# An adaLN block with linear attention and an FP4 feed-forward: gate and up weights unpacked during attention and reloaded from DRAM, first block's input made as one more half

## The chip, the core and the metric

The kernel is one program on one core of a Trainium2 chip. TensorE multiplies matrices, VectorE and ScalarE work element by element, GpSimd (POOL) does the same more slowly, and SyncE issues most transfers. The metric is the device time of one execution in microseconds; the median of several runs counts.

## What is computed

The input x has 4 batches of 1024 tokens with 512 features. Six modulation rows per batch come from a small product of c and wmod. The core of the reference:

```python
h = _layernorm(x) * (1 + ca) + sa
Q, K, V = heads(h @ wq.T + bq), heads(h @ wk.T + bk), heads(h @ wv.T + bv)   # 16 heads of 32
Q, K = elu(Q) + 1, elu(K) + 1
KV = einsum('bhsd,bhse->bhde', K, V)
out = einsum('bhsd,bhde->bhse', Q, KV) / (einsum('bhsd,bhd->bhs', Q, K.sum(-2))[..., None] + 1e-8)
x = x + ga * (out @ wo.T + bo)
h = _layernorm(x) * (1 + cb) + sb
w_gu, w_down = dequant_fp4(gate_up), dequant_fp4(down)      # 8 codes in an int32, fp16 scale per 128
gate, up = split(h @ w_gu.T)                                # 1408 each
y = (silu(gate) * up) @ w_down.T
x = x + gb * y / sqrt(mean(y * y) + 1e-6)
```

## The kernel before

**Precision.** Nearly every product is split: a value is held as a high part and a low part in fp32r, and `split_matmul` (L108) makes three products of 128x128 by 128x512 (high high, high low, low high). For gate and up the weight is an exact FP4 value, so two products are enough. The weight's scale is applied afterwards, when the result is added up in `acc`.

**Attention.** Each batch is worked in two halves of 512 tokens (`j` = 0, 1), a half in four tiles of 128 tokens (`t`). `rounds` (L291) pipelines batches: while batch b makes K, V and Q, batch e = b - 1 makes its output. A tile on TensorE is `project_kv` (L905): a matmul of `ones_rows` and `bk_rows` that puts the K bias into bank `prod[0]` (L939), 12 matmuls for K and 12 for V. K's bank is read by ScalarE, relu and exp (`take_kv`, L439), then by VectorE (`take_k`, L610); TensorE waits for `k_ready` before it writes the next tile's K there. Behind the four tiles come `project_q`, the transposes of the next half's x (`turn_x`) with ScalarE's `modulate` and VectorE's `split_h`, and the output products of batch e (`times_m`), taken by VectorE's `take_o`. The last batch's output is made by `leave` (L1107 on TensorE, L819 on VectorE), with nothing beside it but the start of the feed-forward part: `then["start"]` transposes block 0's input, ScalarE normalizes and modulates it, and VectorE unpacks words 0 and 1.

**Feed-forward.** There are eight blocks of 512 tokens, each with 11 chunks `f` of 128 hidden features. Per chunk TensorE makes 16 gate and up matmuls (four groups `g`, two banks each) and 12 down matmuls for the chunk two before (`LAG` = 2, so in block 0 the chunks 0 and 1 have none). ScalarE takes group 0 from the bank (L1410), VectorE the six others (L1520). In chunks 4 to 7 TensorE transposes the next block's input into `part[0]`, and ScalarE's `modulate` (L1354) reads it twice, into `h_hi` and `h_full`, before TensorE may use that bank again.

**Weights.** They stay in SBUF after block 0. In block 0 SyncE loads the packed words of chunk f + 2 (`load_words`, eight issues that put the same words on eight groups of partitions), VectorE shifts and masks them at the end of chunk f (`unpack`, L1445), 1536 columns: 1024 of gate and up and 512 of down. Of these ScalarE makes `gu_w` (L1341), GpSimd `down_full` (L1296), ScalarE the high part of `down_w` (L1344) and GpSimd the low part. On ScalarE all this is `expand(f + 1)` and stands ahead of `modulate` in chunk f:

```python
                if first and f + 1 < FC:
                    expand(f + 1)
                if not last and TURN_AT <= f < TURN_AT + KC:
                    modulate(n + 1, f - TURN_AT, 0, 1 - par)
```

All engines run their instructions in the order written; semaphores join them.

## Time and profile before

| | us |
|---|---|
| median of 3 runs (1129.81 to 1130.51) | 1130.44 |
| profiled execution, its own time | 1132.19 |
| its span, first to last instruction | 1130.5 |
| TensorE busy, 93% of the span | 1053.6 |
| VectorE busy, 73% | 822.5 |
| ScalarE busy, 46% | 522.6 |
| GpSimd busy, 20% | 228.2 |

Times of instructions are from the one profiled execution. Its span is 1.7 us shorter than its own device time. The mean granted clock of TensorE is 0.979 of full speed. A matmul's duration in the trace overlaps the next one's; what counts for TensorE is the distance from one start to the next. A stretch in which VectorE or another engine waits costs nothing as long as TensorE goes on.

### The profile page before, as it was taken

How to read it: one execution, taken by the hardware profiler on the slowest of the kernel's cores; microseconds unless marked ns; L12 is line 12 of the kernel's file. 1: busy time of each engine (PE TensorE's matmuls, PEld its weight loads, DVE VectorE, ACT ScalarE, POOL GpSimd, SP SyncE). 2: the span in 40 equal slices, each digit the busy share in tenths (PEclk: the TensorE clock that was granted, in tenths of full speed). 3: DMA queues.
4: the chain of work that ended last, by engine and by line, in shares of the span. 5: the costliest groups of instructions: out<-in, count | busy, mean ns of one | idle time of the engine just before them, and what ended most of it. 6: DMA issues, size and time to landing. Idle time of an engine off the chain costs nothing. (4 is left out here: it accounts for less than half of the span.)

```text
span 1130.5 us, 16740 instructions
## 1 busy us (share of the span) xinstructions
PE 1053.6 (93%) x5732; PEld 823.0 (73%) x5732; DVE 822.5 (73%) x1534; ACT 522.6 (46%) x846; POOL 228.2 (20%) x194
## 2 busy tenths in 40 slices
PE   4998899999999999778899999999999999999994
PEld 3756678877887786555677787787877877878883
DVE  5452676767576748988787887877878878878785
ACT  4434442515242422526456546556365564654532
POOL 0000010300120012305341141221322312313122
PEclk9999999999999999889899999999999999999998
DMA  9203201202111015338441012021030210200203
GB/s 364 118 2 113 84 1 38 87 36 80 63 56 43 33 51 139 119 100 153 76 117 38 1 46 77 2 85 38 2 122 1 81 41 1 85 1 4 82 0 122
DMA packets 23068, 76.34 MB, mean 68 GB/s; under 512 B 5573, under 2 KB 6981, under 8 KB 17482
## 3 DMA queue, kind: packets, MB, share of 16 engines
q1 hardware_dynamic: 20152, 60.68, 18.0%
q10 hardware_dynamic: 1826, 7.30, 1.6%
q0 software_dynamic: 1008, 7.34, 1.5%
q8 instruction: 41, 0.67, 0.3%
q14 instruction: 41, 0.34, 0.1%
HBM read 58.46 MB, written 16.86 MB: 67 GB/s over the span
## 5 line engine op out<-in xcount | busy, mean ns | idle before, releaser
L1520 DVE SCALAR_TENSOR_TENSOR acc<-bank,scale,acc 128x512 f32<-128x512 f32 x528 | 369.3, 744 | 114.7 <-PE bank L111 101.5
L111 PE MATMUL bank<-h_hi,gu_w 128*128 128x512 f32 x704 | 285.3, 405 | 13.3 <-ACT h_full L1360 8.1
L111 PE MATMUL bank<-h_lo,gu_w 128*128 128x512 f32 x704 | 278.9, 396 | 0.0
L111 PE MATMUL bank<-down_w,hid_hi 128*128 128x512 f32 x704 | 220.2, 394 | 2.8 <-POOL hid_lo L1327 2.7
L1327 POOL TENSOR_TENSOR hid_lo<-gate,hid_hi 128x512 fp32r<-128x512 f32 x88 | 114.1, 1296 | 389.3 <-ACT hid_hi L1384 389.3
L111 PEld LDWEIGHTS bank<-h_hi,gu_w 128*128 128x128 f32 x704 | 133.7, 190 | 54.3 <-ACT h_full L1360 18.3
L111 PEld LDWEIGHTS bank<-down_w,hid_hi 128*128 128x128 f32 x704 | 132.7, 189 | 35.2 <-issue 3.3
L111 PEld LDWEIGHTS bank<-h_lo,gu_w 128*128 128x128 f32 x704 | 133.7, 190 | 27.0
L111 PE MATMUL bank<-down_w,hid_lo 128*128 128x512 f32 x352 | 137.9, 392 | 0.0
L1384 ACT ACTIVATE hid_hi<-gate 128x512 fp32r<-128x512 f32 x88 | 55.7, 633 | 154.9 <-DVE gate L1503 152.3
L1410 ACT ACTIVATE acc<-bank,scale 128x512 f32<-128x512 f32 x176 | 111.0, 683 | 20.1 <-DVE x L679 13.4
L1379 ACT ACTIVATE gate<-acc 128x512 f32<-128x512 f32 x88 | 55.6, 631 | 107.5 <-DVE acc L1520 106.0
L398 POOL TENSOR_TENSOR x<-x,ga_bo 128x512 f32<-128x512 f32 x32 | 43.1, 1378 | 254.4 <-DVE x L578 218.2
L444 ACT ACTIVATE k_sb<-bank 128x512 f32<-128x512 f32 x32 | 19.2, 599 | 148.7 <-PE bank L111 148.7
L614 DVE SCALAR_TENSOR_TENSOR k_sb<-bank,k_sb 128x512 f32<-128x512 f32 x32 | 22.1, 691 | 83.1 <-ACT k_sb L446 83.1
L111 PEld LDWEIGHTS bank<-down_w,hid_lo 128*128 128x128 f32 x352 | 66.6, 189 | 14.5
L1503 DVE TENSOR_TENSOR gate<-gate,acc 128x512 f32<-128x512 f32 x88 | 60.0, 681 | 0.0
L111 PE MATMUL bank<-m_hi,qn_hi 128*128 128x512 f32 x128 | 52.6, 411 | 3.2 <-DVE qn_lo L669 1.7
L111 PE MATMUL bank<-wv_hi,h_hi 128*128 128x512 f32 x128 | 51.1, 399 | 2.0 <-DVE wv_lo L730 2.0
L622 DVE TENSOR_TENSOR q_sb<-q_exp,q_sb 128x512 f32<-128x512 f32 x32 | 27.1, 847 | 33.5 <-ACT q_sb L465 33.3
L111 PE MATMUL bank<-h_hi,wq_hi 128*128 128x512 f32 x128 | 51.4, 401 | 0.0
L111 PE MATMUL bank<-wk_hi,h_hi 128*128 128x512 f32 x128 | 50.9, 397 | 0.2
(156 smaller groups left out, 1672.2 us busy)
## 6 DMA issues: line engine op xcount, KB each, us to landing
raw<-in_gu_down_words SPq DMA_DIRECT2D x88, 96.0 KB, 3.7
x_in<-x_after_attention SPq DMA_DIRECT2D x8, 1028.0 KB, 4.8
x_res<-x_after_attention SPq DMA_DIRECT2D x8, 1028.0 KB, 6.2
x_in<-in_x SPq DMA_DIRECT2D x8, 1024.0 KB, 5.3
x<-in_x SPq DMA_DIRECT2D x8, 1024.0 KB, 5.3
out<-o_sb POOLq DMA_DIRECT2D x7, 1024.0 KB, 9.3
x_after_attention<-x ACTq DMA_DIRECT2D x5, 1028.0 KB, 5.9
wmod_sb<-in_wmod SPq DMA_DIRECT2D x4, 1024.0 KB, 20.4
```

The lines of the kernel that those rows point to most:

```text
L111: last = nc.tensor.matmul(out, stationary, moving, start=start_first and i == 0, stop=stop_last and i == len(parts) - 1)
L398: last = nc.gpsimd.tensor_tensor(x2[j][:, t, 0:D], x2[j][:, t, 0:D], ga_bo[:], ALU.add)
L444: nc.scalar.activation(k_sb[t][:], prod[0][:], ACT.Relu, scale=-1.0).then_inc(k_relu_ready, 1)
L614: nc.vector.scalar_tensor_tensor(k_sb[t][:], prod[0][:], 0.0, k_sb[t][:], ALU.max, ALU.add).then_inc(k_ready, 1)
L622: nc.vector.tensor_tensor(q_sb[j][:, k, :], q_exp[k % 2][:], q_sb[j][:, k, :], ALU.add).then_inc(q_ready, 1)
L1327: nc.gpsimd.tensor_tensor(hid_lo[s][:], gate[s][:], hid_hi[s][:].bitcast(F32), ALU.subtract).then_inc(hid_ready, 1)
L1379: nc.scalar.activation(gate[s][:], acc[s][0][:], ACT.Silu).then_inc(silu_ready, 1)
L1384: nc.scalar.activation(hid_hi[s][:], gate[s][:], ACT.Copy).then_inc(hid_hi_ready, 1)
L1410: nc.scalar.activation(acc[s][u][:], part[u][:], ACT.Identity, scale=scale[:, u, f, 0:1]).then_inc(acc_first, 1)
L1503: nc.vector.tensor_tensor(gate[s][:], gate[s][:], acc[s][1][:], ALU.mult).then_inc(prod_ready, 1)
L1520: nc.vector.scalar_tensor_tensor(acc[s][u][:], part[(2 * g + u) % 4][:], scale[:, u, f, g:g + 1], acc[s][u][:], ALU.mult, ALU.add).then_in ...
```

## The change

Gate and up are unpacked in the attention loop. Their words make 22 units of 512 columns. A unit has a place, given by batch, half and tile (`UNIT_TILES`): VectorE shifts and masks it, ScalarE converts it to its value in place, and SyncE saves it in a DRAM tensor and loads the unit after the next one. There are two buffers. When the last K, V and Q products of attention no longer read the attention weights, SyncE loads the values chunk by chunk into `gu_w`, which lies on the same memory. The feed-forward's `unpack` and `expand` handle the 512 columns of down alone. The words are laid out eight times in DRAM, so one issue loads all partitions.

Block 0's input becomes one more half of the attention loop: its load, normalize, transposes, modulate and split stand in the last half where another half's would. VectorE does its split with a cast and a subtraction.

To make room, the K bias is no longer a matmul: the rows of `bk` are loaded on all partitions, and VectorE adds them while it copies K out of the bank into `k_in` (`bias_k`). ScalarE and `take_k` read `k_in`, and TensorE waits for `k_biased` instead of `k_ready`. There are three `k_sb` and `v_sb` where there were four. `take_k` stands at the end of a tile's work on VectorE for tiles 0 to 2, and `make_m` is spread 0 / 1, 2 / 3 over the tiles 1, 2, 3 instead of 0 / 1 / 2, 3.

The words of down 2 are no longer loaded together with x of block 1, but behind the last two stores of x2. The order of tensors in SBUF changes too.

```diff
+    gu_values_dram = nc.dram_tensor("gate_up_values", (FC, P, GU), F32).ap()
...
+    k_in = sb("k_in", [P, D])
+    k_sb = [sb(f"k_sb{i}", [P, D]) for i in range(3)]
+    v_sb = [sb(f"v_sb{i}", [P, HEADS, VW]) for i in range(3)]
+    words = [sb(f"words{i}", [P, D], I32) for i in range(2)]
...
+    UNIT_TILES = {(0, 0): (2, 3), (0, 1): (0, 1, 2, 3), (1, 0): (0, 3), (1, 1): (0, 1, 2, 3), (2, 0): (0, 3),
+                  (2, 1): (0, 1, 2, 3), (3, 0): (0, 3), (3, 1): (0, 1)}
+    unit_at = {}
+    for half, tiles in UNIT_TILES.items():
+        for t in tiles:
+            unit_at[half + (t,)] = len(unit_at)
...
+        def load_unit(u):
+
+            if u >= 2:
+                sp.wait_ge(values_saved[u % 2], 16 * (u // 2))
+            source = words_dram[u // 2, :, u % 2 * D:(u % 2 + 1) * D]
+            sp.dma_start(words[u % 2][:], source).then_inc(words_loaded[u % 2], 16)
+
+        def save_unit(u):
+
+            sp.wait_ge(values_ready, u + 1)
+            sp.dma_start(gu_values_dram[u // 2, :, u % 2 * D:(u % 2 + 1) * D],
+                         words[u % 2][:].bitcast(F32)).then_inc(values_saved[u % 2], 16)
+            if u + 2 < 2 * FC:
+                load_unit(u + 2)
...
+        for t in UNIT_TILES[0, 0]:
+            save_unit(unit_at[0, 0, t])
...
-            if b > 0:
-                load_x2(b - 1, 1)
+            for t in UNIT_TILES[b, 0] if b > 0 else ():
+                if t == 3:
+                    load_x2(b - 1, 1)
+                save_unit(unit_at[b, 0, t])
             if b + 1 < BATCH:
                 load_x(b + 1, 1)
                 load_mod(b + 1)
-            load_x2(b, 0)
-            load_ga(b)
-        then["start"]()
+            else:
+                then["load_first"]()
+            for t in UNIT_TILES[b, 1]:
+                if t == 3:
+                    load_x2(b, 0)
+                    load_ga(b)
+                save_unit(unit_at[b, 1, t])
+        load_x2(BATCH - 1, 0)
+        load_ga(BATCH - 1)
+        then["load_weights"]()
...
-            act.wait_ge(k_product, n + 1)
-            wait(act, kv_tile, n - 3)
-
-            nc.scalar.activation(k_sb[t][:], prod[0][:], ACT.Relu, scale=-1.0).then_inc(k_relu_ready, 1)
+            act.wait_ge(k_biased, n + 1)
+            wait(act, kv_tile, b * NT + j * TT + (0, -2, -1, 1)[t])
+
+            nc.scalar.activation(k_sb[t % 3][:], k_in[:], ACT.Relu, scale=-1.0).then_inc(k_relu_ready, 1)
             act.wait_ge(k_relu_ready, n + 1)
-            nc.scalar.activation(k_sb[t][:], k_sb[t][:], ACT.Exp, scale=-1.0).then_inc(k_exp_ready, 1)
+            nc.scalar.activation(k_sb[t % 3][:], k_sb[t % 3][:], ACT.Exp, scale=-1.0).then_inc(k_exp_ready, 1)
             act.wait_ge(v_product, n + 1)
...
+        def values(u):
+
+            act.wait_ge(words_masked, u + 1)
+            half = words[u % 2][:].bitcast(F16).rearrange("p (n two) -> p n two", two=2)[:, :, 1]
+            nc.scalar.activation(words[u % 2][:].bitcast(F32), half, ACT.Copy, scale=FP4_SCALE).then_inc(values_ready, 1)
...
-        act.dma_start(bk_raw[:], bk).then_inc(bk_loaded, 16)
+        act.dma_start(bk_all[:], bk.squeeze(0).partition_broadcast(P)).then_inc(bk_loaded, 16)
...
+                        if (b, j, t) in unit_at:
+                            values(unit_at[b, j, t])
...
+        def bias_k(b, j, t):
+
+            n = b * NT + j * TT + t
+            dve.wait_ge(k_product, n + 1)
+            wait(dve, k_ready, n)
+            if (b, j, t) == (0, 0, 0):
+                dve.wait_ge(bk_loaded, 16)
+            nc.vector.tensor_tensor(k_in[:], prod[0][:], bk_all[:], ALU.add).then_inc(k_biased, 1)
...
+        def unpack_unit(u):
+
+            if u == 0:
+                dve.wait_ge(shifts_loaded, 16)
+            dve.wait_ge(words_loaded[u % 2], 16 * (u // 2 + 1))
+            r = words[u % 2][:]
+            nc.vector.tensor_scalar(r, r, shift_sb[:, 0:1], 3, ALU.logical_shift_left,
+                                    ALU.arith_shift_right).then_inc(words_shifted, 1)
+            dve.wait_ge(words_shifted, u + 1)
+            nc.vector.tensor_scalar(r, r, HALF_BITS, None, ALU.bitwise_and).then_inc(words_masked, 1)
+
...
-                    take_k(b, j, t)
+                    bias_k(b, j, t)
+                    if (b, j, t) in unit_at:
+                        unpack_unit(unit_at[b, j, t])
+                    if t == 3:
+                        take_k(b, j, t)
...
+                    if t < 3:
+                        take_k(b, j, t)
...
+                            split_h(*following(b, j), c) if next_in else then["split_first"](c)
...
-                pe.wait_ge(k_ready, n)
+                pe.wait_ge(k_biased, n)
...
-            nc.tensor.matmul(prod[0][:], ones_rows[:], bk_rows[:], start=True, stop=False)
...
-                    if next_in and k == 2:
+                    if k == 2:
                         for c in range(2):
-                            turn_x(*following(b, j), c)
...
-            wait(sp, gu_ready, f - 1)
             wait(sp, down_full_ready, f - 1)
-            for s in range(NIB):
-                sp.dma_start(raw[f % 2][s * WPG:(s + 1) * WPG, :], words[f]).then_inc(words_loaded[f % 2], 16)
+            sp.dma_start(raw[f % 2][:], words[f, :, GU:GU + D]).then_inc(words_loaded[f % 2], 16)
...
+        def load_first():
+
+            sp.wait_ge(att["turned"], BATCH * JB * KC)
             sp.wait_ge(att["x2_stored"][0], 32)
             load_in(0, 0)
-            sp.dma_start(shift_sb[:], shifts).then_inc(scales_loaded, 16)
-            sp.dma_start(scale16[:], gu_scales).then_inc(scales_loaded, 16)
+
+        def load_weights():
+
+            for u in range(2):
+                sp.wait_ge(att["values_saved"][u], 16 * FC)
+            for f in range(FC):
+                if f == 0:
+                    sp.wait_ge(att["k_product"], BATCH * JB * TT)
+                if f == 4:
+                    sp.wait_ge(att["v_product"], BATCH * JB * TT)
+                if f == 8:
+                    sp.wait_ge(att["q_product"], BATCH * JB * KC)
+                sp.dma_start(gu_w[:, f, :, :, :].rearrange("p g u n -> p (g u n)").bitcast(F32),
+                             gu_values_dram[f]).then_inc(gu_loaded[f], 16)
+            sp.wait_ge(att["q_ready"], BATCH * JB * KC)
+            sp.wait_ge(att["k_biased"], BATCH * JB * TT)
+            sp.wait_ge(att["kv_ready"], BATCH * KC)
...
-            act.wait_ge(masked, f + 1)
-            half = raw[f % 2][:].bitcast(F16).rearrange("p (n two) -> p n two", two=2)[:, :, 1]
-            nc.scalar.activation(gu_w[:, f, :, :, :].rearrange("p g u n -> p (g u n)"), half[:, 0:GU],
-                                 ACT.Copy, scale=FP4_SCALE).then_inc(gu_ready, 1)
             act.wait_ge(down_full_ready, f + 1)
+            if f == 0:
+                act.wait_ge(att["m_product"], BATCH * KC)
+                act.wait_ge(att["ga_bo_ready"], BATCH + 1)
+            if f == 2:
+                act.wait_ge(att["x2_ready"], BATCH * JB)
...
+        def modulate_first(c):
+            act.wait_ge(turned, c + 1)
+            if c == 0:
+                act.wait_ge(mod_loaded, 16)
+            if c < 2:
+                act.wait_ge(att["h_ready"], BATCH * JB * KC)
+            wait(act, h_ready, c - 1)
+            nc.scalar.activation(h_full[c % 2][:], part[FIRST_TURNS[c]][:], ACT.Identity,
+                                 bias=mod_now[:, 2 * KC + c:2 * KC + c + 1],
+                                 scale=mod_now[:, 3 * KC + c:3 * KC + c + 1]).then_inc(h_full_ready, 1)
...
+        def split_first(c):
+
+            dve.wait_ge(h_full_ready, c + 1)
+            if c == 0:
+                dve.wait_ge(att["kv_tile"], BATCH * JB * TT)
+                for u in range(2):
+                    dve.wait_ge(att["values_saved"][u], 16 * FC)
+            nc.vector.tensor_copy(h_hi[0][:, c, :], h_full[c % 2][:]).then_inc(h_hi_ready, 1)
+            dve.wait_ge(h_hi_ready, c + 1)
+            nc.vector.tensor_tensor(h_lo[0][:, c, :], h_full[c % 2][:], h_hi[0][:, c, :].bitcast(F32),
+                                    ALU.subtract).then_inc(h_ready, 1)
...
-                    pe.wait_ge(gu_ready, f + 1)
+                    pe.wait_ge(gu_loaded[f], 16)
...
-        "gu_down_words": np.concatenate([gu, down], axis=2),
+        "gu_down_words": np.tile(np.concatenate([gu, down], axis=2), (1, NIB, 1)),
```

## Rows read from the trace of the kernel before

**Rows 1.** Busy time by engine and stage, granted TensorE clock, DMA share and GB/s.
```profile
core 0: us, PE busy (x) PEld busy (x) DVE busy (x) ACT busy (x) POOL busy (x), PEclk, DMA share, GB/s
0.00:124.50 124.50, 100.03 (x685) 73.36 (x685) 55.07 (x133) 56.83 (x83) 0.62 (x13) 0.96 0.35 136
124.50:445.60 321.10, 316.43 (x2276) 250.27 (x2277) 218.07 (x476) 117.62 (x185) 42.41 (x32) 1.00 0.17 59
445.60:498.80 53.20, 40.17 (x197) 26.52 (x196) 47.15 (x102) 17.71 (x26) 9.72 (x7) 0.87 0.40 117
498.80:591.00 92.20, 77.42 (x304) 58.35 (x303) 75.89 (x120) 52.29 (x77) 37.90 (x29) 0.93 0.57 117
591.00:665.10 74.10, 74.01 (x324) 58.53 (x323) 58.51 (x97) 39.90 (x68) 17.02 (x14) 1.00 0.04 15
546.40:549.60 3.20, 3.20 (x9) 2.52 (x8) 1.82 (x3) 0.00 (x0) 0.97 (x1) 0.50 0.98 132
```

**Rows 2.** The same view for the two halves of batch 2.
```profile
236.24:292.64 56.40, 55.16 (x389) 42.88 (x388) 38.67 (x84) 20.51 (x32) 0.00 (x0) 1.00 0.16 57
292.64:343.43 50.79, 50.79 (x377) 41.05 (x376) 34.68 (x75) 20.52 (x32) 11.84 (x9) 1.00 0.13 48
```

**Rows 3.** Timeline of TensorE in a packed stretch: start us, duration us, instruction.
```profile
396.66 0.39 PE L939 MATMUL bank<-bk_rows,ones_rows 128*128 128x512 f32 x1
396.89 0.39 PE L111 MATMUL bank<-wk_hi,h_hi 128*128 128x512 f32 x1
```

**Rows 4.** Groups by line: count, busy us, mean ns, idle before and its releasers.
```profile
L398 POOL TENSOR_TENSOR x<-x,ga_bo 128x512 f32<-128x512 f32 x32 | 43.1, 1378 | 254.4 <-DVE x L578 218.2 <-DMA x<-in_x 26.2 <-DVE pair L564 9.7
...
L939 PE MATMUL bank<-bk_rows,ones_rows 128*128 128x512 f32 x32 | 15.7, 491 | 6.3 <-DVE k_sb L614 4.1 <-DVE q_sb L622 2.2
...
L587 DVE CAST h_hi<-h_full 128x512 fp32r<-128x512 f32 x32 | 13.4, 419 | 6.6 <-PE bank L111 5.1 <-ACT h_full L435 1.4
...
L1450 DVE TENSOR_SCALAR raw<-raw,shift_sb 128x1536 int32<-128x1536 int32 x11 | 11.1, 1012 | 1.1 <-DMA down_scale<-in_down_scales 1.1
L645 DVE TENSOR_TENSOR full<-bank,ga_all 128x512 f32<-128x512 f32 x16 | 11.0, 685 | 0.3 <-PE bank L902 0.2
L1453 DVE TENSOR_SCALAR raw<-raw 128x1536 int32<-128x1536 int32 x11 | 10.6, 961 | 0.4
```

**Rows 5.** Timelines of VectorE and TensorE in the attention loop, idle time before in brackets.
```profile
91.11 2.47 DVE L571 BATCH_NORM_STATS2 stats<-x_in 128x6 f32<-128x512 f32 x4 [4.75 <-DMA x_in<-in_x]
...
252.38 0.69 DVE L614 SCALAR_TENSOR_TENSOR k_sb<-bank,k_sb 128x512 f32<-128x512 f32 x1 [2.62 <-ACT k_sb L446]
...
260.71 0.69 DVE L614 SCALAR_TENSOR_TENSOR k_sb<-bank,k_sb 128x512 f32<-128x512 f32 x1 [2.98 <-ACT k_sb L446]
...
263.84 0.50 PE L984 MATMUL bank<-recip_diag,sel_rows 128*128 128x512 f32 x1 [1.22 <-DVE full L645]
```

**Rows 6.** Timeline of TensorE at the end of attention.
```profile
470.94 1.47 PE L1566 MATMUL bank<-const_sb,xn 128*128 128x128 f32 x12
...
493.20 0.50 PE L111 MATMUL bank<-m_hi,qn_hi 128*128 128x512 f32 x1 [1.50 <-DVE x L679]
```

**Rows 7.** Timelines of VectorE and SyncE at the first block's start; a DMA issue group.
```profile
502.69 1.23 DVE L97 TENSOR_TENSOR rsqrt_work<-rsqrt_work 128x4 f32<-128x4 f32 x1
...
505.14 0.34 SPq L308 DMA_DIRECT2D x_after_attention<-x  x1
...
down_scale<-in_down_scales SPq DMA_DIRECT2D x11, 128.0 KB, 4.2
```

**Rows 8.** Timelines of TensorE, GpSimd and ScalarE at the first block's chunks 4 to 7.
```profile
534.96 0.50 PE L111 MATMUL bank<-h_hi,gu_w 128*128 128x512 f32 x1 [2.08 <-ACT h_full L1360]
545.55 0.50 PE L111 MATMUL bank<-h_hi,gu_w 128*128 128x512 f32 x1 [1.81 <-ACT h_full L1360]
...
567.28 0.50 PE L111 MATMUL bank<-h_hi,gu_w 128*128 128x512 f32 x1 [2.22 <-ACT h_full L1360]
...
541.94 1.55 POOL L1296 TENSOR_TENSOR down_full<-raw,down_scale 128x512 f32<-128x512 f16 x1 [5.15 <-DVE raw L1453]
...
543.53 0.63 ACT L1344 ACTIVATE down_w<-down_full 128x512 fp32r<-128x512 f32 x1 [0.57 <-POOL down_full L1296]
544.73 0.77 ACT L1360 ACTIVATE h_full<-bank,mod_now_b 128x512 f32<-128x512 f32 x1
```

More of the change, by code:

```diff
@@ L839, in leave @@
                 if j == 0:
-                    then["take_scales"]()
                     reciprocal(e, 1)
@@ L1121, in leave @@
                     times_m(None, e, j, t)
-                    if j == 0 and t == 1:
-                        then["start"]()
         def emit(b, e, more):
@@ L1170, in mlp @@
     hid_lo = [sb(f"hid_lo{i}", [P, TOK], F32R) for i in range(2)]
-    sum_sq = sb("sum_sq", [P, TT])
-    work = [sb(f"rms_work{i}", [P, TT])[:] for i in range(3)]
-    rms = sb("rms", [P, TT])
+    raw = [sb(f"raw{i}", [P, D], I32) for i in range(2)]
+    down_full = sb("down_full", [P, D])
+    down_w = sb("down_w", [P, FC, 2, D], F32R)
     h1 = (sb("h2_hi1", [P, KC, TOK], F32R), sb("h2_lo1", [P, KC, TOK], F32R))
@@ L1440, in finish @@
                 take_y(NB - 1, t)
-        return dict(start=start, blocks=lambda: pairs(act, emit, finish))
+        return dict(start=start, normalize=normalize, modulate=modulate_first,
+                    blocks=lambda: pairs(act, emit, finish))
     def vector(dve):
         def unpack(f):
-            dve.wait_ge(words_loaded[f % 2], 16 * (NIB + 1) * (f // 2 + 1))
+            dve.wait_ge(words_loaded[f % 2], 32 * (f // 2 + 1))
             r = raw[f % 2][:]
```

204 lines of the change are left out of this document (103 added, 101 removed).

## The prediction

> **What bounds the kernel now.** I read the page first (TensorE is busy 93% of the span, VectorE 73%), then cut the span into stages to see where that 93% is not reached [rows 1]. From 124.5 to 445.6 us (attention) and from 591.0 us on (feed-forward blocks 1 to 7) TensorE has hardly a gap. In three places it has: attention of the first batch (100.0 of 124.5 us), the end of attention, 445.6 to 498.8 (40.2 of 53.2 us at clock 0.87), and the first feed-forward block, 498.8 to 591.0 (77.4 of 92.2 us at 0.93). Block 0 takes 92.2 us where block 1 takes 74.1, though it has 24 matmuls fewer (no down products at its first two chunks; 24 x 0.23 = 5.5 us by the spacing in [rows 3]). So at best block 0 could give back 92.2 - 68.6 = 23.6 us. Then I followed the stalls: in block 0 the long ones sit at chunks 4 to 7, where the next block's transposes are made.
>
> **Attention loop, what leaves.** One 512-column bias matmul (L939) stands in each of 32 tiles; in the packed stretch the next matmul starts 0.23 us later [rows 3], 7.4 us in all. The second halves of a batch are packed (50.79 of 50.79 us) and must give all of it [rows 2].
>
> **Attention loop, what comes.** VectorE gets 32 bias additions. It has none now; nearest is L645, PSUM plus SBUF, 128x512, 0.69 us (bound from below the cast at 0.42). I take 0.69. It also gets 22 unpackings of two tensor_scalars on 512 columns: nearest in kind are L1450 and L1453 at 1.01 and 0.96 us for 1536 columns, nearest in size the cast L587 at 0.42 us for 512; a third of the former gives 0.66 a pair, two casts 0.84, two slow instructions 1.38 [rows 4]. I take 0.84. A loaded second half then has 34.7 + 4 x 0.69 + 4 x 0.84 = 40.8 us of VectorE in some 50, a first half 38.7 + 2.8 + 1.7 = 43.2 in 55 [rows 2]. On average it fits; what counts is lateness. TensorE now waits for the bias addition (before: ScalarE relu and exp, then L614), and between a K product and the next tile it has 12 V matmuls, 12 x 0.23 = 2.7 us. By the order of VectorE's work the worst place is tile 2 to 3 of a first half (two make_m, the reciprocal, take_k): about 9 us of work against tiles 8.3 us apart there (252.38 to 260.71 [rows 5]), so lateness of 1.3 us at most, hidden by the 2.7. ScalarE gets 22 copies of 512 columns, 0.63 each as L1344 [rows 8], 14 us, beside 20.5 us of work per half [rows 2]: hidden. If these covers were gone, the additions would cost 32 x 0.69 + 22 x 0.84 = 40.6 us.
>
> Some waits change. TensorE stood 4.1 us in all for take_k ahead of the bias matmul [rows 4], at three tiles up to the first of batch 1. At two of them K and V of the tile before end together, so the whole chain relu, exp, take_k is exposed; the addition alone is shorter by relu and exp, so about 1.1 us comes back at each. The first is lost again: statistics waits for an x load until 91.11 [rows 5], and in the new order take_k and the next bias addition stand behind it, so tile 2 starts some 0.6 us later than now. The 1.22 us wait at 263.84 for make_m's fourth product [rows 5], one in each of three batches, shrinks by 0.5 us, since one make_m moves to the tile before. Sum of the loop: first batch -0.3 (its end hangs on that load), first half of batch 1 -0.9 - 1.1 - 0.5, the two other such halves -1.4 each, three second halves -0.9 each: -8.3 us; I call the parts in the first batch uncertain by 1.5. Start-up: the K bias is now loaded as 256 KB rows beside the loads that gate the start; at the stage's mean of 136 GB/s [rows 1] such a load is 1.9 us, at least nothing if it fits between the others; I take +0.5.
>
> **Transfers.** 22 loads and 22 saves of 256 KB and 11 loads of 512 KB. In the loop the DMA share is 0.17 [rows 1]. A unit's way (unpack, ScalarE, save, load of the unit after next) is about 10 us in which two tiles, some 13 us, pass: hidden. The last 11 loads (5.8 MB) may start from about 420 us and the first reader comes at about 489: at the 117 GB/s of the end stage [rows 1] they take 49 us and the first has landed after 4.5; every chunk gives 6 us more time. Hidden.
>
> **End of attention.** The first block's transposes, normalize and modulate move into the last half. There TensorE pays 16 transposes, about 2.1 us (12 take 1.47 at 470.94 [rows 6]), and VectorE four casts and four subtractions; take_o, which stands right behind finish_kv there, is pushed by them, and the last times_m waits about 0.5 us: +2.6. Behind it the end stage is paced by VectorE (47.2 of 53.2 us [rows 1]). It loses two of three parts of the first unpack (1.92 to 0.84 [rows 4]), scales and splits, so scale_q of the second half comes 1.8 us earlier; the unpack before the wait at 493.20 gives 1.1 more of that wait of 1.50 [rows 6]. -2.9.
>
> **Block 0.** Its start is still held by the last normalization, which ends just before the store at 505.14 [rows 7]; unchanged. Chunks 0 to 3: the unpack shrinks by 1.1 us each time and VectorE drops from some 6.5 us a chunk to 5.4, below TensorE's 28 x 0.23 = 6.4. But words 2 used to be loaded long before; now their load stands behind the last x store, which is issued at 505.14; with 4.2 us to landing [rows 7] they come at about 510.5, 1.5 us after VectorE wants them. Net over chunks 0 to 3: -1.0.
>
> Chunks 4 to 7 are the crux. gu_w's own conversion goes, but the chain stays: VectorE unpacks the next words at the end of a chunk, GpSimd makes down_full (541.94, 1.55 us), ScalarE makes down_w (543.53), then modulate writes h_hi and h_full (0.77), and only then may TensorE reuse the bank: 534.96, 545.55 and so on to 567.28, after waits of about 2 us [rows 8]. The cycle is 32.32 / 3 = 10.77. Its unpack gives 1.1; the half clock after the stall (0.50 from 546.4 to 549.6 [rows 1]) made the nine matmuls behind it cost 1.1 us more. Worked at full clock: 2.4 (matmuls to the last part) + 1.35 (two acc) + 0.84 (unpack) + 1.5 (GpSimd) + 0.7 (down_w with its wait) + 1.5 (modulate) = 8.3 us. TensorE's own work in such a chunk is 7.3, by block 1: (74.1 - 7 x 6.4) / 4, so a gap of 1.0 stays; a gap of 1.22 left the half's clock at 1.00 [rows 2, 5], so I take 8.3; bounds 7.3 and 9.7 (half clock stays). Three cycles: 3 x (10.77 - 8.3) = 7.4; 1.0 more ahead of the first wait and 0.7 behind the last: -9.1. Chunks 8 to 10: -0.6. Block 0: -10.7.
>
> **Sum.** -8.3 + 0.5 + 2.6 - 2.9 - 10.7 = -18.8 us, against the profiled execution's 1132.2 (span 1130.5): 1113.4; against the median 1130.4, 1.8 lower, **1111.6**.
>
> **Rivals.** (1) Block 0 runs packed: chunks 4 to 7 at 7.3 us and words 2 in time: 4 x 1.0 + 1.3 = 5.3 less, 1106.3. For it: the chain misses TensorE's own pace by only 1.0. Against: nothing is taken out of it but the unpack. 14%. (2) VectorE late in the loaded halves: GpSimd adds to x in 1.38 us pieces [rows 4], four in a row, while take_k now reads two SBUF tensors and unpack runs there. A small tensor_tensor of 0.16 us took 1.23 at 502.69 [rows 7] while GpSimd was subtracting. If that hits each of six halves with 1 us beyond the slack, +6: 1117.6. 20%. The Trainium skill, "SBUF — State Buffer", calls the port pair of VectorE and GpSimd an exclusive lock for a whole instruction, for VectorE's two-port modes and two-SBUF inputs, which speaks against moving such work into attention; by it the six halves give 1117.6, without it 1111.6, and the trace agrees with it in the 1.23 us. (3) Slower: VectorE becomes the bound of attention. It decides once a bias addition is over 2.7 us late at most tiles; all 40.6 us of added work on the path: 1111.6 + 40.6 = 1152. Average load speaks against it (43 of 55). 4%. (4) The change doesn't act: SyncE, in order, holds the gu_w loads behind a late wait, up to where words 2 go (505.14, 8 us earlier by then), and block 0 starts 3 to 4.5 us behind that, at 500 to 502 instead of 490: 1122. Against: their named waits are products and saves of the last half, all over before 445.6. 3%. Forecast: 59%.
>
> **Range.** Forecast's own: 1108 to 1115 (cycle 7.3 to 9.7 on four chunks is -4.0 and +5.6 at the ends; first batch 1.5). With rivals 1 and 2: 1105 to 1119. 0.2% of the time (2.3 us) is what a measurement here can tell from no change. Faster 0.93, same 0.02, slower 0.05.
>
> **What the profile after would show.** No L939; TensorE packed in the second halves, each about 49.9 us; k additions starting within 1.3 us of the K product; no wait on gu_loaded; first gate_up about 8 us earlier; the chunk times 8.3 with waits of about 1 us still ended by ScalarE's h_full, clock 1.00; blocks 1 to 7 unchanged at 74.1. Waits on k_biased in the loaded halves, or block 0 above 85 us, would make it wrong.

## The result, and the profile after

The changed kernel takes 1125.3 us (median of 10 runs, 1123.0 to 1128.9), the kernel before 1131.5 beside it. The ratio is 0.9943 (95% interval 0.9923 to 0.9962): faster, but by 6 us and not by 19. The profiled execution took 1125.39 us, its span is 1123.7; before it was 1130.5. So 6.8 us of span were gained where the forecast had 18.8, and 12.0 us have to be found.

Windows of the stages (first batch, rest of attention, end, block 0, block 1) and the two halves of batch 2; columns as in [rows 1]. The end begins with the first matmul of the denominators, block 0 with ScalarE's first product, and a block ends with ScalarE's first silu of the next one:

```profile
0.00:126.56 126.56, 99.58 (x676) 72.30 (x677) 64.11 (x151) 58.64 (x86) 0.57 (x12) 0.95 0.44 161
126.56:448.06 321.50, 315.11 (x2272) 247.43 (x2273) 257.31 (x542) 131.93 (x209) 45.00 (x32) 1.00 0.29 103
448.06:499.27 51.21, 38.54 (x181) 25.23 (x182) 43.50 (x98) 8.13 (x14) 9.39 (x7) 0.87 0.22 83
499.27:588.20 88.93, 77.89 (x325) 59.80 (x324) 74.71 (x126) 45.20 (x71) 39.92 (x30) 0.96 0.25 79
588.20:662.80 74.60, 74.21 (x326) 58.84 (x325) 59.83 (x99) 40.16 (x68) 17.69 (x14) 1.00 0.05 15
...
233.10:288.80 55.70, 54.38 (x385) 42.11 (x385) 44.46 (x100) 21.46 (x34) 0.00 (x0) 1.00 0.22 77
288.80:339.50 50.70, 50.58 (x374) 40.23 (x373) 40.82 (x78) 22.83 (x36) 12.74 (x9) 1.00 0.26 89
```

[rows 1] cut the last three stages at other events, so its 92.20 and 74.10 us must not be set against these. The kernel before, cut as above:

```profile
446.66:499.83 53.17, 40.58 (x197) 26.97 (x198) 47.12 (x103) 17.71 (x27) 9.72 (x7) 0.87 0.38 113
499.83:596.64 96.81, 82.03 (x325) 62.09 (x324) 79.14 (x126) 54.88 (x81) 39.17 (x30) 0.93 0.54 112
596.64:671.20 74.56, 74.47 (x327) 59.00 (x326) 59.88 (x99) 40.20 (x69) 17.76 (x15) 1.00 0.04 15
```

The second half of batch 2 has lost its four bias matmuls and is still 50.7 us long (50.79 in [rows 2]). To see where time went I cut both traces at the same events: the first K matmul of each half, the first matmul of the end (denominators), the first product that ScalarE takes up in block 0, and the twelve ScalarE silu instructions from there.

| stretch | before | after | change | forecast | missed by |
|---|---|---|---|---|---|
| start, to the first K matmul | 24.68 | 26.18 | +1.5 | +0.5 | 1.0 |
| batch 0, two halves | 100.13 | 100.38 | +0.2 | -0.3 | 0.5 |
| batch 1, two halves | 57.69 + 50.79 | 56.30 + 50.28 | -1.9 | -3.4 | 1.5 |
| batch 2, and first half of batch 3 | 56.41 + 50.78 + 56.41 | 55.67 + 50.65 + 55.67 | -1.6 | -3.7 | 2.1 |
| last half | 49.77 | 52.93 | +3.2 | +1.7 | 1.5 |
| end of attention | 53.17 | 51.21 | -2.0 | -2.9 | 0.9 |
| block 0, chunks 0 to 3 | 29.28 | 30.04 | +0.8 | -1.0 | 1.8 |
| block 0, chunks 4 to 7 | 41.34 | 32.98 | -8.4 | -9.1 | 0.7 |
| block 0, the rest | 26.19 | 25.88 | -0.3 | -0.6 | 0.3 |
| blocks 1 to 7 | 518.46 | 520.20 | +1.7 | 0 | 1.7 |

No single place carries the miss. 7.5 of the 12.0 us are gone before block 0: its first gate and up matmul comes at 498.26 where the kernel before had 498.82, and the prediction wanted it about 8 us earlier. The crux itself came out: the cycle of the turn chunks is 8.34 us (forecast 8.3) with waits of 1.2 us ended by h_full, and the clock there is 1.00. TensorE's timeline after, against [rows 8]:

```profile
534.09 0.50 PE L114 MATMUL bank<-h_hi,gu_w 128*128 128x512 f32 x1 [1.23 <-ACT h_full L1442]
542.43 0.50 PE L114 MATMUL bank<-h_hi,gu_w 128*128 128x512 f32 x1 [1.18 <-ACT h_full L1442]
550.77 0.50 PE L114 MATMUL bank<-h_hi,gu_w 128*128 128x512 f32 x1 [1.19 <-ACT h_full L1442]
```

Four other things stand out. First, a K/V product in a packed stretch. In the packed halves its matmuls started 0.229 us apart before (mean of the 92 distances between them in each half); now they start 0.233 apart. (Behind a run of small matmuls the second start comes 0.34 us after the first; before, the bias matmul stood in that place.)

```profile
201.64 0.51 PE L114 MATMUL bank<-wk_hi,h_hi 128*128 128x512 f32 x1
201.98 0.39 PE L114 MATMUL bank<-wk_lo,h_hi 128*128 128x512 f32 x1
...
204.08 0.40 PE L114 MATMUL bank<-wk_lo,h_hi 128*128 128x512 f32 x1
204.31 0.39 PE L114 MATMUL bank<-wk_hi,h_lo 128*128 128x512 f32 x1
```

Second, the end of attention: a TensorE wait of 3.31 us, GpSimd's additions, and VectorE beside them.

```profile
474.94 0.50 PE L114 MATMUL bank<-m_hi,qn_hi 128*128 128x512 f32 x1 [3.31 <-DVE x L739]
...
467.72 1.51 DVE L1539 TENSOR_SCALAR raw<-raw,shift_sb 128x512 int32<-128x512 int32 x1
469.26 1.20 DVE L1542 TENSOR_SCALAR raw<-raw 128x512 int32<-128x512 int32 x1
...
464.41 5.77 POOL L448 TENSOR_TENSOR x<-x,ga_bo 128x512 f32<-128x512 f32 x4 [30.26 <-DMA x<-in_x]
```

The wait stands where the kernel before did its transposes (470.94, [rows 6]). The two unpack instructions, a third as long in columns as before, take 1.51 and 1.20 us; undisturbed, the first of them takes 0.49 in the next listing. In the kernel before GpSimd's additions were over when the unpack came, and it took its usual time:

```profile
460.74 5.97 POOL L398 TENSOR_TENSOR x<-x,ga_bo 128x512 f32<-128x512 f32 x4 [26.21 <-DMA x<-in_x]
467.19 1.01 DVE L1450 TENSOR_SCALAR raw<-raw,shift_sb 128x1536 int32<-128x1536 int32 x1
```

 Third, words 2 in block 0, and fourth, batch 0:

```profile
510.92 0.49 DVE L1539 TENSOR_SCALAR raw<-raw,shift_sb 128x512 int32<-128x512 int32 x1 [2.33 <-DMA down_scale<-in_down_scales]
...
91.94 2.47 DVE L622 BATCH_NORM_STATS2 stats<-x_in 128x6 f32<-128x512 f32 x4 [5.05 <-DMA x_in<-in_x]
94.33 0.67 DVE L674 SCALAR_TENSOR_TENSOR k_sb<-k_in,k_sb 128x512 f32<-128x512 f32 x1
95.11 0.69 DVE L668 TENSOR_TENSOR k_in<-bank,bk_all 128x512 f32<-128x512 f32 x1
...
95.86 0.80 PE L114 MATMUL bank<-wk_hi,h_hi 128*128 128x512 f32 x1 [3.90 <-DVE k_in L668]
```

TensorE waits 3.90 us for the second bias addition, which stands behind take_k, which stands behind statistics, which waits for an x load.

### The profile page after: what moved, and what is told of

The parts are those of the page before. It is cut to its first block and busy times, and to the rows that moved or that the text cites. A ratio compares the mean times of both kernels' runs of the same rounds, so it can differ in the third digit from the quotient of the medians.

```text
span 1123.7 us, 16766 instructions
## 1 busy us (share of the span) xinstructions
PE 1046.7 (93%) x5700; PEld 814.3 (72%) x5700; DVE 862.0 (77%) x1611; ACT 519.6 (46%) x850; POOL 231.1 (21%) x193
## 5 line engine op out<-in xcount | busy, mean ns | idle before, releaser
L114 PE MATMUL bank<-down_w,hid_hi 128*128 128x512 f32 x704 | 217.4, 390 | 2.0 <-POOL hid_lo L1406 2.0
L494 ACT ACTIVATE k_sb<-k_in 128x512 f32<-128x512 f32 x32 | 20.2, 633 | 165.9 <-DVE k_in L668 165.8
L448 POOL TENSOR_TENSOR x<-x,ga_bo 128x512 f32<-128x512 f32 x32 | 45.5, 1450 | 248.4 <-DVE x L629 208.0
L1604 DVE TENSOR_TENSOR gate<-gate,acc 128x512 f32<-128x512 f32 x88 | 65.0, 739 | 0.0
L114 PE MATMUL bank<-wk_hi,h_hi 128*128 128x512 f32 x128 | 54.9, 429 | 6.5 <-DVE k_in L668 4.1
L114 PE MATMUL bank<-wk_hi,h_lo 128*128 128x512 f32 x128 | 51.5, 402 | 0.0
```

The lines of the kernel that those rows point to most:

```text
L114: last = nc.tensor.matmul(out, stationary, moving, start=start_first and i == 0, stop=stop_last and i == len(parts) - 1)
L448: last = nc.gpsimd.tensor_tensor(x2[j][:, t, 0:D], x2[j][:, t, 0:D], ga_bo[:], ALU.add)
L494: nc.scalar.activation(k_sb[t % 3][:], k_in[:], ACT.Relu, scale=-1.0).then_inc(k_relu_ready, 1)
L1604: nc.vector.tensor_tensor(gate[s][:], gate[s][:], acc[s][1][:], ALU.mult).then_inc(prod_ready, 1)
```

## Experiments

Times are medians; the kernel before ran beside each (1129.9 to 1132.7 us), so a ratio says more than a time.

### The bias alone, the placement alone, the unpacking left out

The first is the kernel before with the bias addition of the change (the rows of bk loaded on all partitions, k_in, and take_k behind VectorE's other work of a tile) and nothing else of it:

```diff
-            nc.tensor.matmul(prod[0][:], ones_rows[:], bk_rows[:], start=True, stop=False)
+            nc.vector.tensor_tensor(k_in[:], prod[0][:], bk_all[:], ALU.add).then_inc(k_biased, 1)
```

> The kernel before with one part of the change alone: the bias matmul of each K/V tile goes and VectorE adds the bias into k_in (with take_k behind the other VectorE work of the tile, as in the changed kernel). No unpacking moves, the weights stay where they were in SBUF. Measured so far on the changed kernel: seven halves lose only 3.3 us where the forecast had 7.4, and its K and V matmuls start 0.233 us apart instead of 0.229. Theory P (the forecast's term is right, and something else in the change takes it back: placement or the unpacking): halves of 49.9 us where they were 50.79, K and V matmuls 0.229 us apart, the loop about 7.5 us shorter, start-up 0.5 to 1.5 us longer, 1124. Theory Q (removing the matmul is worth less than its spacing, because the first 512-column matmul behind small ones takes 0.34 us whoever it is, and the additions come late at the interleaved tiles): halves of about 50.2, the loop 3.5 us shorter, 1128.

Measured: 1128.3 us, ratio 0.9966 (0.9941 to 0.9990), K and V spacing 0.229. A window of its second half of batch 1:

```profile
182.94:232.80 49.86, 49.86 (x373) 40.31 (x372) 36.19 (x70) 20.65 (x32) 12.28 (x9) 1.00 0.20 70
```

49.86 us, packed: the forecast's term of 0.23 us a tile is right where TensorE is packed. In the first halves little comes out: 56.27 us in batch 2 (before 56.41), since there TensorE waits 0.78 and then 1.22 us for VectorE's make_m, where it waited 1.22 alone. The half at 338.93 took 57.82, at a clock of 0.97.

The second is the kernel before at the changed kernel's addresses:

```diff
-    weights = {n: (sb(f"{n}_hi", [P, KC, D], F32R), sb(f"{n}_lo", [P, KC, D], F32R)) for n in ("wq", "wk", "wv")}
+    sb("front_gap", [P, 160])
+    weights = {n: (sb(f"{n}_hi", [P, KC, D], F32R), sb(f"{n}_lo", [P, KC, D], F32R)) for n in ("wk", "wv", "wq")}
...
-    x_in = [sb(f"x_in{j}", [P, TT, D]) for j in range(JB)]
+    x_in = [sb("x_in0", [P, TT, D])]
+    sb("x_in_gap", [P, 8])
+    x_in.append(sb("x_in1", [P, TT, D]))
...
```

> The kernel before with nothing changed but the SBUF addresses of the attention tensors, which are set to those of the changed kernel (weights in the order wk, wv, wq, x_in halves 32 bytes apart, and so on). Theory L (placement makes the K and V matmuls of the changed kernel start 0.233 us apart instead of 0.229): spacing 0.233 here too, 24 x 0.004 x 32 = 3 us more in the loop, 1133.5. Theory N (the spacing comes from what the other engines or the DMA do beside it): spacing 0.229, halves of 50.79 as before, 1130.5.

Measured: 1132.3 us, ratio 1.0010 (0.9993 to 1.0026). The total can't tell it, the trace can: K and V spacing 0.233, and the same half at

```profile
182.99:234.13 51.14, 51.14 (x378) 41.03 (x377) 33.24 (x67) 20.53 (x32) 12.00 (x9) 1.00 0.19 68
```

51.14 us for the same instructions that took 50.79. Placement costs TensorE time.

The third leaves VectorE's and ScalarE's part of the units out:

```diff
-            nc.vector.tensor_scalar(r, r, shift_sb[:, 0:1], 3, ALU.logical_shift_left,
-                                    ALU.arith_shift_right).then_inc(words_shifted, 1)
...
-            nc.scalar.activation(words[u % 2][:].bitcast(F32), half, ACT.Copy, scale=FP4_SCALE).then_inc(values_ready, 1)
```

> The changed kernel, but VectorE's two tensor_scalars and ScalarE's conversion of each of the 22 units are left out, while the loads and saves of the units stay (they carry other finite data, so the gate and up weights of the feed-forward part are not the reference's). Theory C (the unpacking in attention disturbs TensorE, through the port VectorE shares with GpSimd and lateness): the halves get shorter by 0.4 us each, loop 3 us less, 1122. Theory L (placement): nothing but noise in the loop, K and V spacing still 0.233, 1125. If the DMA traffic of the units is what slows the matmuls, this run also stays at 0.233, and only the run with the bias alone tells them apart.

Measured: 1123.6 us, ratio 0.9927 (0.9903 to 0.9950). Spacing 0.233, second halves 50.22 and 50.22 (changed kernel 50.28 and 50.65), first halves of batches 2 and 3 55.67 and 55.66 (55.67 in both). Only the first half of batch 1 gains a little, 55.74 instead of 56.30: its wait for make_m is 1.31 us instead of 1.84. So the unpacking as such costs attention 0 to 0.6 us a half. That part of rival 2 of the prediction is not where the time went. The other part, additions and take_k coming late, was not taken out by itself, but the second half of batch 2 above shows no room for it: TensorE is busy 50.58 of 50.70 us.

### Which part of the placement

> The kernel before with the attention weights in another order in SBUF (wk, wv, wq for wq, wk, wv) and nothing else. The run with all attention addresses of the changed kernel had its K and V matmuls 0.233 us apart instead of 0.229. Theory W (it is the address of the moving weights wk and wv): 0.233 here, second halves of 51.1. Theory S (it is the address of the stationary h): 0.229, second halves of 50.8.

> The kernel before with a gap of 32 bytes ahead of h_hi, so that h_hi and h_lo and all behind them lie 32 bytes higher; in the changed kernel h_hi lies at an odd multiple of 32 bytes, in the kernel before at an even one. Theory S32 (the stationary h off a multiple of 64 bytes costs 0.004 us a matmul): spacing 0.233, second halves of 51.1. Theory W: 0.229 and 50.8.

> The kernel before with h_hi and h_lo placed behind k_sb and v_sb, about 16 KB higher, where the changed kernel has them, but at a multiple of 64 bytes. Theory F (the region of SBUF that h lies in, or its distance to the weights, counts): spacing 0.233 and second halves of 51.1. Theories W and S32: 0.229 and 50.8.

```diff
+    sb("h_gap", [P, 8])
     h_hi, h_lo = sb("h_hi", [P, KC, TOK], F32R), sb("h_lo", [P, KC, TOK], F32R)
```

One profile each; the diff is that of the second. The same half in the three, in this order, each from its own trace:

```profile
181.52:232.31 50.79, 50.79 (x378) 41.06 (x376) 33.34 (x67) 20.52 (x32) 11.99 (x9) 1.00 0.19 68
```

```profile
181.88:233.02 51.14, 51.14 (x377) 41.03 (x376) 33.29 (x67) 20.51 (x32) 11.99 (x9) 1.00 0.20 68
```

```profile
183.00:233.78 50.78, 50.78 (x377) 41.05 (x376) 33.25 (x67) 20.52 (x32) 11.99 (x9) 1.00 0.19 68
```

For the K and V matmuls order and region don't matter, 32 bytes do: the run with the gap alone, the diff above, reproduces the whole effect (spacing 0.233; 0.229 in the two others). In the changed kernel it is `x_in_gap`, 32 bytes, that puts h_hi and h_lo off a multiple of 64.

The next kernel is the changed one with a gap of 32 bytes ahead of h_hi and another ahead of h2_hi0:

```diff
+    sb("h_gap", [P, 8])
     h_hi, h_lo = sb("h_hi", [P, KC, TOK], F32R), sb("h_lo", [P, KC, TOK], F32R)
...
     h_full = [sb(f"h2_full{i}", [P, TOK]) for i in range(2)]
+    sb("h2_gap", [P, 8])
```

> The changed kernel with two gaps of 32 bytes, so that h_hi and h_lo of attention, and h, hid and down_w of the feed-forward part, all start at multiples of 64 bytes. Nothing else. A 32-byte gap ahead of h_hi alone made the second halves of the kernel before 51.14 us instead of 50.79. Theory S32 (a tensor 32 bytes off costs TensorE time): K and V matmuls 0.229 us apart, second halves 49.9, attention 2.5 to 3 us shorter; blocks 1 to 7 back from 520.2 to 518.5 us or less; 1125.3 less 4.5 is 1121. Rival: the longer blocks have another cause, so only attention gains: 1122.5.

Measured: 1121.3 us, ratio 0.9894 (0.9875 to 0.9913). K and V 0.228 apart (wq 0.229 where both kernels had 0.233), seven halves 366.5 us where the changed kernel needs 369.0, blocks 1 to 7 at 518.1 where it needs 520.2. In these blocks two things moved, and not the same way: the gate and up matmuls start 0.230 us apart instead of 0.233, the down matmuls 0.229 instead of 0.227. A first half of batch 2 or 3 is now 1.2 us shorter than before (forecast 1.4), a second half 0.6 (forecast 0.9; it waits 0.35 us for take_o).

### The start

```diff
-        act.dma_start(bk_all[:], bk.squeeze(0).partition_broadcast(P)).then_inc(bk_loaded, 16)
...
+        act.dma_start(bk_all[:], bk.squeeze(0).partition_broadcast(P)).then_inc(bk_loaded, 16)
         act.dma_start(bv_all[:], bv.partition_broadcast(P)).then_inc(late_loaded, 16)
```

> The changed kernel with the load of bk_all issued later, beside that of bv_all, and nothing else. Theory B (the 256 KB of bk_all stand in front of the x and wmod loads that gate the start): first K matmul at about 24.7 instead of 26.2, 1.5 us less. Rival V (the start varies by itself: another run with the same early load began at 24.5): the start anywhere between 24.5 and 26.2, no difference in the median beyond 0.5 us.

Measured: 1123.9 us, ratio 0.9938 (0.9914 to 0.9962), first K matmul at 23.54. One profile can't tell: with the early load the eight profiles taken begin at 24.5 to 26.4 (mean 25.8), and ten without it at 23.1 to 24.9 (mean 24.1). So the early load costs about 1.7 us on the mean; the start also varies by itself by 2, and two of the eight with it begin as early as those without.

### Words 2, weight loads, VectorE's order, and the input

```diff
             load_in(1, 0)
+            load_words(2)
...
-            for f in range(2, FC):
+            for f in range(3, FC):
```

> The changed kernel with the load of the down words of chunk 2 ahead of the last x store on SyncE's queue instead of behind it. The changed kernel's VectorE waits 2.33 us for them until 510.92. Theory W (that wait is on the path of the first chunks): the wait goes, first to fourth chunk end 2 to 2.3 us earlier, 1123. Rival: VectorE was not what TensorE waited for there, or the next load is late in its place: less than 0.7 us.

Measured: 1123.8 us, ratio 0.9922 (0.9907 to 0.9937). The same unpack now follows its predecessor without a wait, and chunks 0 to 3 take 27.6 us instead of 30.0. (This stage took 29.6 to 30.2 us in the seven profiles that load words 2 late, and 27.5 to 29.0 in the five that load them early. In this profile the end of attention was 1.7 us longer, so less shows in its total.)

```profile
508.75 2.06 DVE L1622 SCALAR_TENSOR_TENSOR acc<-bank,scale,acc 128x512 f32<-128x512 f32 x3
510.72 0.48 DVE L1540 TENSOR_SCALAR raw<-raw,shift_sb 128x512 int32<-128x512 int32 x1
```

Next, nine of the loads of gu_w go behind the last x load:

```diff
-            for f in range(FC):
...
+            for f in range(2):
+                load_values(f)
...
             load_in(1, 0)
+            for f in range(2, FC):
+                load_values(f)
```

> The changed kernel with nine of the eleven gate and up weight loads (f = 2 to 10) issued behind the last x load and the second x_in load, at about 459 instead of 422 to 435 us. Theory D (these 512 KB loads delay the x load at 457.64, so GpSimd's additions start at 464.41 and not near 462, and run beside VectorE's unpack, whose two instructions then take 1.51 and 1.20 us instead of 0.48 and 0.43): additions from about 462, wait of 3.31 us at 474.94 down to about 2, 1124. Rival: the x load waits for the store that is issued at 452.74 and not for the weights: nothing changes in the end stage.

Measured: 1125.8 us, ratio 0.9933 (0.9913 to 0.9952). GpSimd's additions start at 465.62, the wait is 3.34 us. My theory fell: the weight loads don't delay the x load. Counted from the start of the end, that load is issued 1.0 us later than in the kernel before (457.64 after 448.06, 455.26 after 446.66), and the additions start 2.3 us later; why was not found.

```diff
-                then["unpack"](j)
-                if j == 0:
-                    reciprocal(e, 1)
+                if j > 0:
+                    then["unpack"](j)
                 for t in range(TT):
                     marks[e, j] = take_o(None, e, j, t)
+                    if j == 0 and t == 0:
+                        reciprocal(e, 1)
+                    if j == 0 and t == 1:
+                        then["unpack"](j)
```

> The changed kernel with the order of VectorE in the end of attention changed: the first take_o stands ahead of the reciprocal, and the unpack of words 0 behind the second take_o, not ahead of both. Theory V (TensorE's wait of 3.31 us at 474.94 is VectorE's order: unpack under GpSimd's lock and the reciprocal stand ahead of take_o): the wait falls below 1 us and the end stage from 51.2 to about 49, 1123. Rival: the second half's reciprocal or spread is late instead, and the end stage keeps its 51 us.

Measured: 1122.7 us, ratio 0.9906 (0.9881 to 0.9932). The end, and VectorE there:

```profile
448.54:496.45 47.91, 36.83 (x181) 24.23 (x182) 41.08 (x98) 8.13 (x13) 9.10 (x7) 0.89 0.23 89
```

```profile
469.81 0.69 DVE L739 TENSOR_TENSOR x<-bank,x 128x512 f32<-128x512 f32 x1 [1.19 <-PE bank L114]
...
475.36 0.47 DVE L1542 TENSOR_SCALAR raw<-raw,shift_sb 128x512 int32<-128x512 int32 x1
475.86 0.43 DVE L1545 TENSOR_SCALAR raw<-raw 128x512 int32<-128x512 int32 x1
```

take_o starts at 469.81, and the 3.31 us wait is gone; the unpack, out of GpSimd's additions, is back at 0.47 and 0.43 us. The edit moves the reciprocal as well as the unpack, so the 3.3 us are not divided between the two: in the changed kernel the reciprocal's instructions also stood ahead of take_o, 470.38 to 474.28, and the last of them took 1.63 us beside a GpSimd product where it takes 0.69 here.

Last of the single ones, the first block's input back in the end of attention, where the kernel before had it:

```diff
-                            split_h(*following(b, j), c) if next_in else then["split_first"](c)
+                            split_h(*following(b, j), c)
...
                 for t in range(TT):
                     times_m(None, e, j, t)
+                    if j == 0 and t == 1:
+                        for c in range(KC):
+                            then["turn"](c)
```

> The changed kernel with one part undone: the first feed-forward block's transposes, normalize, modulate and split stand again in the end of attention, as they did before, and not in the last half. The forecast's terms: 2.6 us less in the last half, up to 1.8 us more at the end, 1124.5. Theory H (the transposes cost nothing where they were, since TensorE waited there for VectorE anyway: the changed kernel has a wait of 3.31 us at 474.94 in their place): last half about 3.4 us shorter (49.3 instead of 52.9), the end stage the same within 1 us, 1122.5.

Measured: 1122.0 us, ratio 0.9918 (0.9893 to 0.9944). Last half and end:

```profile
393.74:443.17 49.43, 48.99 (x361) 39.00 (x360) 35.38 (x77) 16.08 (x26) 12.37 (x9) 1.00 0.52 192
443.17:495.16 51.99, 41.47 (x197) 27.97 (x198) 46.22 (x106) 13.97 (x21) 9.60 (x7) 0.84 0.22 82
```

The last half is 3.5 us shorter, and the end lies within the 50.1 to 53.0 us that it takes with the changed code (below). Theory H held: the transposes ran in a wait; moved into a packed half they cost all they have.

### Together

> The changed kernel with five repairs together: placement at multiples of 64 bytes, late load of bk_all, words 2 ahead of the last x store, the first block's input in the end of attention again, and there take_o ahead of reciprocal and unpack (the four splits follow one take_o later). Alone they gave, by their traces: placement 4.0 (2.4 in seven halves and 2.1 in blocks 1 to 7, less noise), late load about 1.6, words 2.4, input 2.7, order 3 us. If the forecast's mechanism was right and these five were what took it back, they add up: 1125.3 - 12 to - 13.7 = 1112 to 1113.5, near the 1111.6 of the forecast. Rival: the repairs of the end stage overlap, since the transposes fill the wait that the new order removes, so input and order together give only 3: 1114.5.

> The five repairs without the fourth: the first block's input stays in the last half, as in the changed kernel. If the repairs add up: 2.7 us above the kernel with all five. If the end stage's two repairs overlap (the transposes then take TensorE time that is no longer a wait): the same as the kernel with all five within 1 us.

```diff
-                    if t == 0:
+                    late = (b, j) == (0, 1)
+                    if t == late:
                         if next_in:
                             for i in range(TT):
                                 statistics(*following(b, j), i)
```

> As the kernel with all five repairs, and in the second half of batch 0 VectorE's statistics of the next input stand behind the second bias addition instead of ahead of it. In the changed kernel TensorE waits 3.90 us at 95.86 for k_in, because take_k and the second addition stand behind statistics, which wait for an x load that lands at about 91 (1.81 and 1.39 us of waits before). Theory O (the order is what makes that wait): it falls below 2 us, 1.5 to 3 us less than the kernel with five. Rival: the statistics are late in their new place too and hold the third addition: no difference.

> The changed kernel with its input kept in the last half, the four repairs of the kernel without the fourth (placement, late bk_all, words 2 early, VectorE's order at the end of attention), and the statistics of batch 0's second half behind the second bias addition. The kernel with five repairs took 1114.91 us, with the statistics moved 1110.55, and without the fourth repair 1111.81. If the two gains are in different places (batch 0, and the last half with the end stage) they add up: 1111.8 - 3.4 = 1108.4. Rival: an earlier start of the later halves meets late x loads and gives some back: 1110.

The five repairs are placement, the late load of bk_all, words 2 early, VectorE's order in the end, and the input moved back.

| kernel | us | ratio to before (95%) | last half + end |
|---|---|---|---|
| five repairs | 1114.9 | 0.9854 (0.9830 to 0.9878) | 48.7 + 54.1 |
| without the input's move back | 1111.8 | 0.9830 (0.9806 to 0.9855) | 54.3 + 48.0 |
| five, statistics later | 1110.6 | 0.9805 (0.9780 to 0.9830) | 48.7 + 54.1 |
| best: without the move back, statistics later | 1105.6 | 0.9801 (0.9777 to 0.9825) | 52.3 + 47.6 |

The repairs of the end overlap, as the rival said: once VectorE's order is mended there is no wait for the transposes to hide in, and in this combination the splits even make TensorE wait 5.25 us for scale_q of the second half. With that order the change's own place for the input is at least as good: last half and end together take 102.3 us against 102.8, and 100.0 against 102.7 with the statistics later. The statistics behind the second bias addition turn the wait of 3.90 us into

```profile
92.62 0.46 PE L957 MATMUL bank<-v_sb,k_sb 128*32 128x33 f32 x32 [0.88 <-DVE k_sb L675]
93.41 0.50 PE L114 MATMUL bank<-wk_hi,h_hi 128*128 128x512 f32 x1 [0.34 <-DVE k_in L669]
```

and the second half of batch 0 and the first of batch 1 together go from 101.8 us (five repairs) to 98.4. The best kernel is 19.7 us faster than the changed one by the times and 20.1 by the spans (1103.6 and 1123.7), but 16 by the ratios (0.9801 and 0.9943), each to the kernel before beside it. By the ratios it can't be told from the five with the statistics later (0.9805). Some 3.5 us of the span stand in its first half, 50.2 us at a clock of 0.98 where the changed kernel had 53.8 at 0.94: that one ran at half clock from 32.9 to 36.3 and from 73.8 to 77.3 us, the best one nowhere in this half. The kernel without the move back has a first half of 50.2 us too, the two with it 54.7 and 54.2; no run shows why, and it should not be credited to the repairs.

## Why the prediction was wrong, by its steps

- **Direction** was right, size wrong: outside the range of 1105 to 1119. None of the rivals was the cause. Rival 2 priced VectorE's collisions with GpSimd at 6 us in the loaded halves; the run without the unpacking and the packed second halves show that they cost next to nothing there. The collision came in the end of attention instead, which no case named. Rivals 1, 3 and 4 did not happen (chunks 4 to 7 not packed; second halves packed; no wait on gu_loaded). The forecast's own range was also too narrow at the top: its slowest cycle adds 5.6 us, which gives 1117.2 and not 1115.
- **"Blocks 1 to 7 unchanged at 74.1"** and 0.23 us a matmul everywhere: the failed step, and the largest. The change moves tensors in SBUF, and the prediction gave placement no term. By the run at the changed addresses 0.35 us in each of eight halves, 2.8, and in blocks 1 to 7 the 1.7 by which they grew (the aligned run takes 2.1 back): 4 to 5 of the 12.0 us. The 1.7 stand in blocks 2, 4 and 6, where the gate and up matmuls went from 0.228 to 0.233 us apart; blocks 1, 3, 5 and 7 already had 0.233 before (last section).
- **Bias matmul, -7.4**: right by itself where TensorE is packed (49.86 against 49.9). The terms of 0.5 for make_m were not: that wait is 1.32 us where it was 1.22. **Batch 0** came out at -0.35 with placement mended, against -0.3.
- **Start, +0.5**: the mis-sized term; 1.7 by the means, near the upper bound of 1.9 that the prediction had worked out and then not taken.
- **Input into the last half, +2.6**: some 3.5. The wait for the last times_m is 1.36 us and not 0.5, since the splits and take_o queue on VectorE.
- **End, -2.9**: from the two profiles -2.0, but this stage varies: 53.2 to 56.8 us in six profiles with the code before, mean 55.3, and 50.1 to 53.0 in six of the changed one's, mean 51.8. That is -3.5, so the term holds. What the step missed is that 3 us more were to be had: the prediction gave the shorter unpack its full gain (1.92 to 0.84; its rows give 1.01 + 0.96 = 1.97) and didn't ask whether it would run beside GpSimd, where it takes 2.7.
- **Chunks 0 to 3, -1.0**: +0.8. The late words 2 were seen, at 1.5 us; they cost 2.33 of wait and 2.4 of time. Beside it an L1604 product takes 1.55 us instead of 0.68 while GpSimd works.
- **Chunks 4 to 7, -9.1**: -8.4, cycle and clock as forecast. But see the clock below.

The Trainium skill, "SBUF — State Buffer", section "Who interferes with whom", lists tensor_scalar among the VectorE operations that can hold the port pair shared with GpSimd, the later one waiting for the whole instruction. The trace agrees: 1.51 and 1.20 us beside GpSimd's additions, 0.47 and 0.43 once they are moved out.

## What to carry to other kernels

Work taken out of a stage gives its time only if TensorE was busy there, and work put in costs its time only if TensorE is: the transposes were free in a wait and cost 3.5 us in a packed half, so price both places before a move. When a change touches the list of SBUF tensors, compare a packed stretch of unchanged matmuls first; a few thousandths of a microsecond each are several microseconds in a kernel of 5,700. And where a queue or an engine works in order, ask of each moved item what was hidden behind it: a broadcast ahead of the first x load, words behind a store, an unpack ahead of take_o.

## What the runs showed of the hardware

- **32 bytes of placement.** With h_hi and h_lo 32 bytes off a multiple of 64, the K and V matmuls that have them as the stationary operand start 0.233 us apart instead of 0.229, and a half of 50.79 us takes 51.14. It would be wrong to read from this that multiples of 64 are fast. In the feed-forward part gu_w is the stationary operand and h the moving one; block n has its h in h2_hi0 and h2_lo0 when n is even and in a second pair when it is odd. By the addresses of the kernels as built (remainder divided by 64, in bytes):

| kernel | gu_w | h, even blocks | h, odd blocks | gate and up spacing, even / odd |
|---|---|---|---|---|
| before | 32 | 32 | 0 | 0.228 / 0.233 |
| changed | 0 | 32 | 32 | 0.233 / 0.233 |
| aligned | 0 | 0 | 0 | 0.230 / 0.230 |

The kernel before shows both in one trace. Four gate and up and three down matmuls take 1.59 us in block 2, and 1.62 in block 3:

```profile
672.77 0.39 PE L111 MATMUL bank<-h_hi,gu_w 128*128 128x512 f32 x1
...
677.53 0.39 PE L111 MATMUL bank<-h_hi,gu_w 128*128 128x512 f32 x1
...
745.45 0.40 PE L111 MATMUL bank<-h_hi,gu_w 128*128 128x512 f32 x1
...
750.32 0.39 PE L111 MATMUL bank<-h_hi,gu_w 128*128 128x512 f32 x1
```

(The second line of each pair starts three such groups behind the first, 4.76 and 4.87 us.) What fits K, V, gate, up and down alike is that the matmuls are slow where the two operands have different remainders; the down matmuls have equal ones in all three kernels and start 0.227 to 0.230 us apart. The wq products don't fit: both operands on multiples of 64, they start 0.233 us apart in the kernel before and 0.229 in the aligned one. No run tried this rule, and it is not shown.
- **The granted clock differs between executions of the same work.** In the kernel before, 534 to 577 us ran at 0.88; with only the order of the attention weights changed the same window ran at 0.96, and four chunks there took 35.4 us instead of 38.4:

```profile
534.00:577.00 43.00, 34.83 (x148) 27.07 (x146) 33.46 (x48) 24.34 (x36) 20.58 (x15) 0.96 0.63 142
```

That order is not what did it: the run at the changed addresses has it too and ran at 0.88 there, as did the two other placement runs. So up to 3 of the 8.4 us gained in chunks 4 to 7 are a clock that the code of the kernel before gets in one profile of five without the change. In the twelve profiles with the changed code these chunks took 32.9 to 33.0 us each time.
- **Spread of the start.** With the same loads in the same order the first K matmul came between 24.5 and 26.4 us.
